# Reordering the hand-over between two attention stages, and the cross values of the first head group, in an eight-core decoder layer

**Trace summary.** How to read it: one execution, slowest core, us unless ns; L and a number is a source line. 1 busy time by engine, 2 the same in 40 slices (tenths; PEclk the granted TensorE clock), 3 DMA queues, 4 the chain that set the end, 5 groups by cost and what they waited for, 6 DMA issues and landing times. The chain is left out here.

```text
span 393.1 us, 7008 instructions; the slowest of 8 cores (388.8 to 393.1 us)
## 1 busy us (share of the span) xinstructions
PE 370.9 (94%) x2630; PEld 345.1 (88%) x2630; DVE 271.2 (69%) x610; ACT 248.1 (63%) x447; POOL 227.7 (58%) x220
## 2 busy tenths in 40 slices
PE   8989999999979897999999999999999999998884
PEld 7889998988879896799899999999999999988753
DVE  3658759697856898379569569569569566564655
ACT  3655453654314866678777778778978978576031
POOL 2757576585814666386586586486586475552130
PEclk9999999999989999899999999999999999999998
DMA  7943846310004014007007007001411301001000
GB/s 211 270 164 88 222 127 147 123 38 18 2 0 175 3 46 168 2 0 268 2 2 268 0 2 268 2 9 46 163 61 47 133 9 49 0 4 51 0 2 14
DMA packets 6945, 31.48 MB, mean 80 GB/s; under 512 B 1280, under 2 KB 1536, under 8 KB 4736
## 3 DMA queue, kind: packets, MB, share of 16 engines
q1 hardware_dynamic: 6912, 31.04, 24.5%
HBM read 30.90 MB, written 0.13 MB: 79 GB/s over the span
## 5 line engine op out<-in xcount | busy, mean ns | idle before, releaser
L147 PE MATMUL b_slot<-wb_hi,ctx_features_hi 128*128 128x256 f32 (+1 forms) x200 | 59.7, 299 | 1.1 <-PEq L179 1.1
L148 PE MATMUL b_slot<-wb_lo,ctx_features_hi 128*128 128x256 f32 (+1 forms) x200 | 56.3, 282 | 0.0
L149 PE MATMUL b_slot<-wb_hi,ctx_features_lo 128*128 128x256 f32 (+1 forms) x200 | 56.0, 280 | 0.0
L837 POOL TENSOR_TENSOR wb_lo<-wb_raw,wb_hi 128x512 fp32r<-128x512 f32 (+1 forms) x16 | 38.1, 2386 | 18.2 <-DVE q_lo L1431 7.8
L1443 DVE TENSOR_REDUCE mxp<-b_slot 128x1 f32<-128x800 f32 (+1 forms) x32 | 31.0, 985 | 14.1 <-PE b_slot L149 14.0
L1217 ACT ACTIVATE probs_cross<-b_slot,mxx 128x800 f32<-128x800 f32 (+1 forms) x32 | 29.5, 926 | 14.5 <-DVE mxx L1447 14.1
L147 PEld LDWEIGHTS b_slot<-wb_hi,ctx_features_hi 128*128 128x128 f32 (+1 forms) x200 | 36.8, 184 | 1.5 <-issue 1.2
L148 PEld LDWEIGHTS b_slot<-wb_lo,ctx_features_hi 128*128 128x128 f32 (+1 forms) x200 | 36.8, 184 | 0.7
L149 PEld LDWEIGHTS b_slot<-wb_hi,ctx_features_lo 128*128 128x128 f32 (+1 forms) x200 | 36.9, 185 | 0.0
L1041 POOL TENSOR_TENSOR rx<-ssq,neg_half 128x5 f32<-128x5 f32 (+2 forms) x16 | 22.0, 1375 | 24.7 <-DVE ssq L1346 24.2
L1133 ACT ACTIVATE kx_sq<-b_slot 128x512 f32<-128x512 f32 (+1 forms) x31 | 16.0, 517 | 28.8 <-PE b_slot L149 28.6
(11 more groups left out here) (363 smaller groups left out, 1197.6 us busy)
## 6 DMA issues: line engine op xcount, KB each, us to landing
wb_raw<-dram_w_group SPq DMA_DIRECT2D x8, 1024.0 KB, 9.6
wp_raw<-dram_w_proj SPq DMA_DIRECT2D x8, 512.0 KB, 4.4
key_rows<-dram_abc_vg SPq DMA_DIRECT2D x3, 1024.0 KB, 7.8
sqk_raw<-dram_abc_sqk SPq DMA_DIRECT2D x3, 768.0 KB, 6.0
wo_raw<-dram_abc_wo SPq DMA_DIRECT2D x4, 512.0 KB, 4.9
ff_raw<-dram_w_gate SPq DMA_DIRECT2D x2, 1024.0 KB, 6.3
ff_raw<-dram_w_up SPq DMA_DIRECT2D x2, 1024.0 KB, 7.0
ff_raw<-dram_w_down SPq DMA_DIRECT2D x2, 1024.0 KB, 6.7
```

The source lines that it names most:

```text
L147: pe.matmul(out, lh, rh, start=first, stop=False, **kw)
L148: pe.matmul(out, lh, rl, start=False, stop=False, **kw)
L149: return pe.matmul(out, ll, rh, start=False, stop=last, **kw)
L837: pool.tensor_tensor(wb["w"][1][:, :, heads], wb["raw"][g % 2][:, :, heads], wb["w"][0][:, :, heads].bitcast(F32), ALU.subtract).then_inc( ...
```

**Starting point.**

| | us |
|---|---|
| device time, median of 3 runs | 393.78 (393.43 to 394.75) |
| the profiled execution, device time | 394.81 |
| its span, slowest core (core 7) | 393.1, mean granted TensorE clock 0.988 |
| core 0 in the same execution | 388.8, clock 0.996 |
| core 4 in the same execution | 391.0, clock 0.992 |
| TensorE busy | 370.9 (94% of the span) |
| VectorE, ScalarE, GpSimd busy | 271.2, 248.1, 227.7 |

**Task.**

```python
x = _layernorm(x + _L0_attn_ref(x, Wq, Wk, Wv, Wg, Ws, Wo, g_norm_weight))
x = _layernorm(x + _L0_xattn_ref(x, ctx_2048, ...))
x = _layernorm(x + _L0_ffn_ref(x, w_gate, w_up, w_down))

# end of the first attention (o: outputs of the recurrence, per head of 128)
g = (hidden_states @ Wg).reshape(b, t, H, DV)
o = o * rsqrt(mean(square(o), axis=-1, keepdims=True) + EPS) * g_norm_weight
o = o * (g * sigmoid(g))
return o.reshape(b, t, VALUE_DIM) @ Wo

# second attention
ln_out = _ln(hidden_states, ln_w, ln_b)
q  = _ln(_fp8_linear_pertensor(ln_out, wq, wq_scale, q_in_scale))      # per head
k  = _ln(_fp8_linear_pertensor(ln_out, wk, wk_scale, k_in_scale))
v  = _fp8_linear_pertensor(ln_out, wv, wv_scale, v_in_scale)
core = _gqa(q, k, v)                      # softmax(q k^T / sqrt(d)) v
qx = _ln(_fp8_linear_pertensor(ln_out, wqx, wqx_scale, qx_in_scale))
kx, vx = split(einsum('bsi,oi->bso', cond, w_kv_x))
kx = _ln(kx)                              # cond: 1601 rows
xout = _gqa(qx, kx, vx)
catq = _div_clamp_fp8(concat([core, xout]), proj_smooth)
return einsum('bsi,oi->bso', catq, wproj) * (proj_in_scale * proj_w_scale)
```

**Change tried.** In stage one VectorE treats the last outputs pair by pair, and the centring of the next weights moves from ahead of them to behind them; the norm of the first context keys moves from there to stage two. TensorE turns the first pair inside the products of the step before, and fills (matmuls of the identity, whose result nobody reads) stand in two places. At the opening of stage two ScalarE drains two context units before it copies the turned keys, VectorE splits those keys ahead of the norm of its own heads, and a fill falls from 14 matmuls to 10. In group 0 the spread row sums get a PSUM use of their own ("RS", 0), the first cross values come ahead of the turned queries, and VectorE takes the queries' norm ahead of the row sums and of the centring. The parts left out are the list of names, a wait for the new order of the key norms, the split into turned units of three and one context tiles, and the renumbered semaphores.

```diff
--- before.py
+++ after.py
@@ -570,42 +570,53 @@
                     outputs_gated(i)
                     sums_of_squares(i)
 
-            ssq, rx = cx["ssq"], cx["rx"]
+            ssq = cx["ssq"]
             dve.wait_ge(cx["x_squared"], 1)
             dve.tensor_reduce(ssq[:, 0:UNIT], keys_sq, AX.X, ALU.add).then_inc(cx["x_summed"], 1)
             dve.wait_ge(cx["x_summed"], 1)
             dve.tensor_scalar(ssq[:, 0:UNIT], ssq[:, 0:UNIT], 1.0 / P, EPS, ALU.mult, ALU.add).then_inc(cx["x_eps"], 1)
-            centre_group(dve, wb, 1)
+            dve.wait_ge(s["small_in"], 16)
+            for n in ("inv", "inv_smooth"):
+                dve.reciprocal(par[n], par[n])
             rows = lambda x, p: x[:, p].rearrange("p t h n -> p (t h) n")
-            for p in range(NP):
+
+            def last_gated(p):
+                dve.wait_ge(s["osq_done"], NP * (STEPS - 1) + p + 1)
+                sl.wait_out(dve, "vg", STEPS - 1, p)
+                dve.tensor_tensor(og[:, p].rearrange("p t h n -> p (t h n)"), at("o", STEPS - 1)[:, p], sg[:, p].rearrange("p t n -> p (t n)"), ALU.mult).then_inc(s["last_gated"], 1)
+
+            def last_sums_of_squares(p):
                 c4 = slice(4 * p, 4 * p + 4)
                 dve.wait_ge(s["osq_done"], NP * (STEPS - 1) + p + 1)
-                sl.wait_out(dve, "vg", STEPS - 1, p)
                 dve.tensor_reduce(ss[:, c4], rows(osq, p), AX.X, ALU.add).then_inc(s["sum2_ready"], 1)
                 dve.wait_ge(s["sum2_ready"], STEPS + p)
                 dve.tensor_scalar(ss[:, c4], ss[:, c4], 1.0 / P, EPS, ALU.mult, ALU.add).then_inc(s["ss_ready"], 1)
-                dve.tensor_tensor(og[:, p].rearrange("p t h n -> p (t h n)"), at("o", STEPS - 1)[:, p], sg[:, p].rearrange("p t n -> p (t n)"), ALU.mult).then_inc(s["last_gated"], 1)
-            for p in range(NP):
+
+            def last_normed(p):
                 c4 = slice(4 * p, 4 * p + 4)
                 dve.wait_ge(s["rms_ready"], STEPS + p)
                 dve.wait_ge(s["last_gated"], p + 1)
                 dve.tensor_tensor(rows(og, p), rows(og, p), rms[:, c4].unsqueeze(2).broadcast_to([P, 4, P]), ALU.mult).then_inc(s["gated"], 1)
-            for p in range(NP):
+
+            def last_low(p):
                 hi, lo = (z[:, p].rearrange("p t h n -> p (t h n)") for z in ogT)
                 dve.wait_ge(s["ogT_hi"], STEPS + p)
                 dve.scalar_tensor_tensor(out=lo, in0=at("oT", STEPS - 1)[:, p], scalar=gw[:, 0:1], in1=hi.bitcast(F32), op0=ALU.mult, op1=ALU.subtract).then_inc(s["last_low"], 1)
+
+            last_sums_of_squares(0)
+            last_gated(0)
+            last_sums_of_squares(1)
+            last_normed(0)
+            last_gated(1)
+            last_normed(1)
+            last_low(0)
             outputs_added(STEPS - 2)
-            dve.wait_ge(s["small_in"], 16)
-            for n in ("inv", "inv_smooth"):
-                dve.reciprocal(par[n], par[n])
+            last_low(1)
+            centre_group(dve, wb, 1)
             pscale, ln = par["pscale"], par["ln"]
             dve.tensor_tensor(pscale[:, 0:1], pscale[:, 0:1], pscale[:, 1:2], ALU.mult)
-
             dve.tensor_scalar(ln[:, 0:2], ln[:, 0:2], ln[:, 2:3], P ** -0.5, ALU.mult, ALU.mult)
             dve.tensor_scalar(ln[:, 4:6], ln[:, 4:6], ln[:, 6:7], P ** -0.5, ALU.mult, ALU.mult)
-            dve.wait_ge(cx["x_copied"], 1)
-            dve.wait_ge(cx["x_rms"], 1)
-            dve.tensor_tensor(keys, keys, rx[:, 0:UNIT].unsqueeze(2).broadcast_to([P, UNIT, P]), ALU.mult).then_inc(cx["x_normed"], 1)
             outputs_added(STEPS - 1)
 
         @block.tensor
@@ -686,16 +697,18 @@
                     m = pair_turned(i, p)
                 sl.filled(m, "oT", i)
 
-            def outputs_projected(i):
-                pe.wait_ge(s["wo_split"], i + 1)
-                sl.wait_free(pe, "Wo", i)
-                sl.wait_out(pe, "oT", i)
-                for t in range(TT):
-                    for n in range(2 * NP):
-                        p, h = divmod(n, 2)
-                        m = three(pe, at("Wo", i)[:, 0, t * D:(t + 1) * D], tuple(z[:, p, t, h, :] for z in ogT), tuple(z[:, p, h, :] for z in wo[i % 2]),
-                                  n == 0, n == 2 * NP - 1)
-                sl.filled(m, "Wo", i)
+            def outputs_projected(i, steps=range(2 * NP * TT)):
+                if steps.start == 0:
+                    pe.wait_ge(s["wo_split"], i + 1)
+                    sl.wait_free(pe, "Wo", i)
+                    sl.wait_out(pe, "oT", i)
+                for k in steps:
+                    t, n = divmod(k, 2 * NP)
+                    p, h = divmod(n, 2)
+                    m = three(pe, at("Wo", i)[:, 0, t * D:(t + 1) * D], tuple(z[:, p, t, h, :] for z in ogT), tuple(z[:, p, h, :] for z in wo[i % 2]),
+                              n == 0, n == 2 * NP - 1)
+                if steps.stop == 2 * NP * TT:
+                    sl.filled(m, "Wo", i)
 
             pe.wait_ge(s["memsets"], 1)
             fill_array(pe, const["ones"], at("s", 0)[:, 0, 0:P], 13)
@@ -730,7 +743,7 @@
                 else:
                     sl.wait_free(pe, "X0")
                     pe.wait_ge(wb["split_ctx"], 1)
-                    for t in range(UNIT // 2):
+                    for t in range(UNIT - 1):
                         context_tile(pe, flat(at("X0")), t, t, c, wb["w"])
                 sl.wait_free(pe, "RT", i)
                 pe.wait_ge(s["pn_ready"], i + 1)
...
@@ -757,14 +770,18 @@
                         m.then_inc(s["last_o"], 1)
                 if i < STEPS - 1:
                     sl.filled(m, "o", i)
-            outputs_projected(STEPS - 2)
+            outputs_projected(STEPS - 2, range(0, 7))
 
             sl.wait_free(pe, "oT", STEPS - 1)
-            for p in range(NP):
-                pe.wait_ge(s["gated"], STEPS + p)
-                pair_turned(STEPS - 1, p).then_inc(s["last_turned"], 1)
+            pe.wait_ge(s["gated"], STEPS)
+            pair_turned(STEPS - 1, 0).then_inc(s["last_turned"], 1)
+            outputs_projected(STEPS - 2, range(7, 2 * NP * TT))
+            sl.wait_free(pe, "Wo", STEPS - 1)
+            fill_array(pe, ident, at("Wo", STEPS - 1)[:, 0, 0:P], 2)
+            pe.wait_ge(s["gated"], STEPS + 1)
+            pair_turned(STEPS - 1, 1).then_inc(s["last_turned"], 1)
+            fill_array(pe, ident, at("Wo", STEPS - 1)[:, 0, 0:P], 2)
             pe.wait_ge(s["wo_split"], STEPS)
-            sl.wait_free(pe, "Wo", STEPS - 1)
             for p in range(NP):
                 pe.wait_ge(s["last_low"], p + 1)
                 for t in range(TT):
...
@@ -902,7 +919,7 @@
 
         small = lambda *use: order.append((use, 4))
         for uses, slot in (((("X", 0, 1), ("X", 1, 0), ("XT", 0, 1), ("C", 0, 0, 1), ("C", 0, 1, 1), ("T", 0, 0), ("QK", 1)), 0),
-                           ((("X", 0, 2), ("X", 1, 1), ("X", 1, 2), ("P", 1), ("T", 0, 1)), 1),
+                           ((("X", 0, 2), ("X", 1, 1), ("X", 1, 2), ("P", 1), ("T", 0, 1), ("RS", 0)), 1),
                            ((("HT",), ("XT", 0, 0), ("C", 0, 0, 0), ("C", 0, 1, 0), ("XT", 1, 0), ("XT", 1, 1)), 2),
                            ((("PO",), ("QK", 0), ("KT",), ("X", 1, 3), ("OX", 0)), 3),
                            ((("X", 0, 3), ("PK",), ("SS", 0), ("V", 0), ("SP", 0), ("OS", 0)), 4)):
...
@@ -1091,8 +1109,8 @@
             low_group(pool, wb, 1, "own")
             self_normed(0)
             x_roots(1, 0)
+            x_roots(1, 1)
             qk_roots(1)
-            x_roots(1, 1)
             x_last_normed(1)
             pool.wait_ge(s["qk_lo"], 2)
             low_group(pool, wb, 2, "own")
@@ -1165,13 +1183,15 @@
                 pair_of = ps[:, 1].rearrange("p (t j d) -> p j t d", t=TT, j=2)
                 if f == 1:
                     act.activation(vs[:, 1], pair_of[:, 0], ACT.Copy)
-                    act.wait_ge(s["qk_stat"], 5)
+                    act.activation(vs[:, 0], pair_of[:, 1], ACT.Copy)
+                    act.wait_ge(s["inputs_read"], 1)
                 last = act.activation(qk_raw[:, f % 2, 0:4].rearrange("p h d -> p (h d)"), ps[:, 0], ACT.Copy)
-                if f % 2:
+                if f == 1:
+                    sl.release(last, "P", f)
+                elif f % 2:
                     last.then_inc(s["qk_copied"], 1)
-                    if f > 1:
-                        sl.wait_full(act, "OS", f - 1)
-                    for j in range(2) if f > 1 else [1]:
+                    sl.wait_full(act, "OS", f - 1)
+                    for j in range(2):
                         last = act.activation(vs[:, (f + j) % 2], pair_of[:, j], ACT.Copy)
                     sl.release(last, "P", f)
                 else:
@@ -1260,14 +1280,18 @@
 
             def sums_copied(g):
 
-                act.wait_ge(s["rows_ready"], g + 1)
-                act.activation(rsum_rows[:], sums_at(g), ACT.Copy).then_inc(s["rows_copied"], 1)
+                if g == 0:
```

(66 more changed lines are left out.)

**Forecast.** TensorE, busy 94% of the span, was taken to bound the kernel. Stage one -2.5, opening -1 and group 0 -2.5 sum to -6 us, taken as -5.3: 388.5 us, range 386.0 to 391.3.

**After the run.** Run time went down by 1.4%.

| | before | changed |
|---|---|---|
| device time, median (us) | 393.78 | 388.90 |
| ratio of the two | | 0.9858, 95% interval 0.9843 to 0.9873 |
| span of the slowest core, profiled execution | 393.1 | 387.0 |
| spans of all cores, profiled execution | 388.8 to 393.1 | 385.8 to 387.0 |
| TensorE busy, slowest core | 370.9 | 367.7 |

What follows compares the result with a forecast made beforehand.

Steps and rivals of the forecast that it cites:

- The two causes: TensorE's waits at stage one's end, stage two's opening and group 0, and the 1.2 GHz clock behind the first and third.
- Stage one: -2.5 us foretold: End of stage one: pair-by-pair work with centring behind, and TensorE kept busy so the clock holds, -2.5 us.
- earlier low parts: End of stage one: low parts of the last outputs come about 1.1 us earlier, against a 1.10 us TensorE wait.
- the two stretches at 0.86 and 0.72: Profile stretches of the slowest core at lowered clock behind the stage-one wait, said to lose 1.7 us of full clock.
- The opening: -1 us foretold: Opening of stage two: the split ahead of the norm fills VectorE's wait for the roots, -1 us.
- the change removes no work: Whole kernel: the change adds little work, a few fills, and removes none.
- Group 0: -2.5 us foretold: Group 0: covered norm wait gives at most -1.9 and -1.7 us, counted as -2.5 because of ScalarE's queue.
- eight cross values cover the wait: Group 0: eight cross values cover TensorE's 1.93 us wait for the normed queries, at most -1.9 and -1.7 us.
- ScalarE's queue, which gains less: Group 0: copies of the last turned probabilities, at 166.36 us, hang on this queue, so only -2.5 us was counted.
- The discount to -5.3: Whole kernel: the -6 us sum taken as -5.3 because the eight cores need not all lose their clock dips.
- The strongest way to the other side: Clock falls elsewhere on some core and new waits give the gains back, 394.5 us; slower overall had chance 0.03.

**Why the prediction was right, and which terms were off.**

The prediction was 388.5 us (range 386.0 to 391.3) with a sum of -6 us taken as -5.3; the kernel came from 393.78 to 388.90 us, -4.9, ratio 0.9858 (0.9843 to 0.9873). The two causes that it named, the clock and the shorter waits, are the ones that the runs show; three of its terms were off, and their errors partly cancelled.

**The main cause.** The time is that of the slowest of eight cores, and about half of the gain is TensorE's clock on that core. Before, at the output products behind the last waits of stage one and at the cross values behind the wait for group 1's queries, the granted clock fell to 1.2 GHz for about 3 us, on some cores and in some executions: a core that held it ended at 389.0 us, one fall made that 390.9 and two 392.5. In the changed kernel none of 32 core spans shows one; their median is 386.35 and their slowest in an execution 387.1 us. With nothing but fills (matmuls of the identity) put on those waits of the kernel before, 2, 4 and 8 of them, 31 of 32 spans held the clock, no stretch got shorter than on a core that had held it before, and the time fell by 0.66% (ratio 0.9934, 0.9915 to 0.9954), 2.6 us, of the 5.6 that the whole change's ratio stands for. The other half is shorter waiting on every core, 389.0 to 386.35 us, and it comes from the end of stage one and the opening of stage two: with only these parts of the change, a core that held its clock ended at 386.2 us.

**Stage one: -2.5 us foretold (1.1 for earlier low parts and 1.7 for the clock, taken as 2.5), -2.3 measured.** The end of stage one took 14.13 us on a core whose clock fell and takes 11.79 us now. The low parts came 0.8 us sooner and not the 1.1 of the wait, since on cores that held the clock the stretch went from 12.58 to 11.79; the clock's share is 1.5 us (1.7 foretold from the two stretches at 0.86 and 0.72). The prediction laid the held clock to TensorE being kept busy, fills included; the changed kernel without its two fills there waits 0.61 us, shows no fall on 24 core spans and takes 388.84 us. So the order seems to do it; but only about two of 24 would have fallen there before, so the fills' part is not excluded.

**The opening: -1 us foretold, -1.46 measured (19.99 to 18.53).** The term was mis-sized because it left out the fill, cut from 14 to 10: the prediction said that the change removes no work. Before, TensorE's fill ran 0.9 us beyond the moment at which its next inputs were written (inputs ready 9.24 us after the first context matmul, their first product at 10.15). With 14 put back into the changed kernel the opening took 19.1 us, so the shorter fill is 0.57 us of the gain and 0.9 us is left for the order of drains, split and norm. A fill costs nothing only while it ends before the wait does.

**Group 0: -2.5 us foretold, -1.9 measured on a core whose clock had fallen, and none on one that had held it.** The prediction had eight cross values cover the wait for group 1's normed queries. They cover 1.1 of its 1.93 us, and group 0, up to the first scores of group 1, went from 27.89 to 25.78 us where the clock had held (0.35 of it by the parts of the change ahead of group 0). But from there to the third unit of cross values it went from 3.14 to 5.06 us. The prediction had allowed for that ("ScalarE's queue, which gains less") and put it at 1.1 of 3.6 us; it is 1.9. This is the term that failed most: TensorE arrives earlier and waits 1.66 us for a PSUM slot whose copy stands on ScalarE behind 3.0 us of weight copies (2.00 and 1.04). With group 0's part alone on the kernel before, a core that held the clock gained nothing (389.0 before, 389.3 with it), and still the time fell to a ratio of 0.9961 (0.9944 to 0.9978): what this part gives is only that the clock no longer falls in group 0. It left the end of stage one alone, and there cores seem to have fallen as before: in five of ten executions the slowest core ended at 390.5 to 392.1 us with a mean clock of 0.995. That ScalarE's order is what takes the saving back is read from the timeline; no kernel with the copies ahead of the weights was run.

**The sum.** On a core with both falls before, from the parts: -2.3 - 1.45 - 1.9 = -5.7 us, near the -6 foretold because an opening that gave more made up for a group 0 that gave less. The discount to -5.3 was for cores that might keep a fall; none did. The strongest way to the other side, a clock that falls elsewhere, did not come: the new wait of 1.66 us and the remaining one of 0.83 us have no low level behind them.

The Trainium skill, "TensorE: Matmul & The Clock Gate", section "What's actually happening", says that a hardware block sets the share of clock pulses that reach the array by how busy TensorE has been, and that the window in which it looks runs freely and does not begin anew with a kernel. The traces here fit both: the low level came only behind waits of TensorE, and with waits alike to 0.1 us it came on cores 4 to 7 of the profiled execution of the kernel before (they ended at 391.0 to 393.1 us, the others at 388.8 to 390.0) and on other cores in other executions.

**What to carry to other kernels.**

When eight cores run the same program and the slowest counts, compare the granted clock and the span core by core before anything else: a fall that hits half of the core executions is in nearly every device time, and a few idle matmuls sized to the wait, or useful work moved into it, buy it back (2.6 us here). Take the stretches with it, since a mean clock also counts the low level behind the last matmul and can hide a fall (0.995 here, on cores that ended some 1.5 us late). Reckon a saving only up to the next queue that the earlier engine will meet: shortening group 0 by 1.7 us on TensorE by its own reordering was worth nothing while ScalarE still had 3 us of copies ahead of the one that TensorE needs. And measure a fill before its count is set; too long, it is plain work: fills of 4, 9 and 15 on the same waits kept the clock up as well, but the median core ended 2.3 us later than one that had held its clock before, and the time stayed at 393.73 us.

**What was not expected of the hardware.**

- An fp32 fill of the 128x128 identity is two matmul instructions and takes 0.24 us at full clock (18 in 2.17 us).
- The low level came behind short waits: 0.46 and 1.10 us with 1.19 us of work between them at the end of stage one, 0.96 and 1.93 us with 3.1 us of work between them in group 0. It came on 68 of 144 core spans, though the second wait of each pair was 1.09 to 1.10 and 1.92 to 1.93 us on all eight cores of the profiled execution. Single waits of 1.66 us (changed kernel) and 1.05 us (opening, before) had none behind them.
- It can also fall near the kernel's start: on one core of the kernel with the sized fills, at 0.86 and 0.71 from 8 to 16 us, behind a wait of 1.88 us (0.6 us on the core that ended first). That core was the slowest of its execution, at 391.2 us. What decides on which core the clock falls stays open.
